# Twelve 2-bit slot types per 32-bit word, kept in engine registers, in a graph transformer block

### What does this kernel compute?

```python
xn = _layernorm(x, axis=-1)
# graph layer, typed products (4 node types)
def _typed_matmul(x, W, node_type):
    all_t = jnp.einsum('ni,tio->tno', x, W)
    return all_t[node_type, jnp.arange(x.shape[0])]
k = _typed_matmul(h, k_linears, node_type)      # q and v likewise
...                                             # q, v through 8 relation matrices; softmax over incoming edges
out = _typed_matmul(agg, a_linears, node_type)
out = jax.nn.sigmoid(skip)[node_type][:, None] * out
...
x = x + graph_layer + mixer
x = x + ffn(_layernorm(x))                      # only the KK = 3124 rows with the highest router score
```

### Which lines change?

`slots` on VectorE no longer makes two rows of 16-bit offsets. It multiplies the type of each slot (0 to 3) with 4^i, i being its place among twelve, and sums each group of twelve into one 32-bit word: five words for 52 slots. TensorE loads the five words into registers before slot 0 of the table stage, and VectorE does the same. From then on `type_of` gives the type of a slot by a shift and a mask on a register, and a product with the stride of the layout gives the offset. TensorE keeps its five registers from the table stage to the output stage, so the second row of offsets, its way through device memory and TensorE's loads in the output loop are gone.

```diff
--- before.py
+++ after.py
@@ -29,6 +29,9 @@
 ACT_AT = (1, 1, 5, 7, 9, 11, 13, 15)
 DVE_AT = (2, 4, 8, 11)
 NTS = (N + T * (P - 1)) // P
+IN_WORD = 12
+WORDS = -(-NTS // IN_WORD)
+assert T == 4
 KQV, KV = 3 * C, 2 * C
 CH = 256
 HALF = CH // P
@@ -270,7 +273,6 @@
     d_tab_rows = d_tab.rearrange("n (r k) -> (n r) k", r=R)
     d_pair = nc.dram_tensor("xl_and_sum", (NTS * P, PAIR), f32)
     d_slots = nc.dram_tensor("slot_nodes", (2, P, NTS), i32)
-    d_wat = nc.dram_tensor("slot_types", (1, NTS), i16)
 
 
     ARENA, E_SIZE = 56272, 5400
@@ -337,6 +339,7 @@
     f_arg = [tiny(H)[0:1, :] for _ in range(2)]
     top = tiny(H)[0:1, :]
     padm = tiny(1)
+    type_words = tiny(WORDS, i32)
 
 
     lo_E, lo_S = lo_R, lo_R + E_SIZE
@@ -385,8 +388,7 @@
     no_node = view(lo, 1); lo += 1
     node_i, from_i = view(lo, NTS, dt=i32), view(lo + NTS, NTS, dt=i32); lo += 2 * NTS
     w_off, w_cmp = view(lo, NTS), view(lo + NTS, NTS); lo += 2 * NTS
-    w_off_i = view(lo, NTS // 2, dt=i16); lo += NTS // 2
-    wa_off_i = view(lo, NTS // 2, dt=i16); lo += NTS // 2
+    w_power, w_parts, w_sums = view(lo, WORDS * IN_WORD), view(lo + WORDS * IN_WORD, WORDS * IN_WORD), view(lo + 2 * WORDS * IN_WORD, WORDS); lo += 2 * WORDS * IN_WORD + WORDS
     own_row = view(lo, NTS); lo += NTS
     assert lo <= lo_S + 3200
 
@@ -479,7 +481,6 @@
     wsel, picked, picked_n, low_part = view(lo, KT), view(lo + KT, KT, dt=i32), view(lo + 2 * KT, KT, dt=i32), view(lo + 3 * KT, KT); lo += 4 * KT
     node_mod, node_div, node_bits = view(lo, NTS), view(lo + NTS, NTS), view(lo + 2 * NTS, NTS, dt=i32); lo += 3 * NTS
     slot_rest = view(lo, NTS, dt=i32); lo += NTS
-    wa_at_i = view(lo, NTS // 2, dt=i16); lo += NTS // 2
     thr, got = view(lo, 1), view(lo + 1, 1); lo += 2
     cand, cntp, reach = (view(lo + i * RADIX, RADIX - 1) for i in range(3)); lo += 3 * RADIX
     ones_bf = view(lo, P // 2, dt=bf16); lo += P // 2
@@ -565,7 +566,7 @@
     out_out, OUT_OUT = rows_in.sems[NGA], ROWS_END + 16 * NTS
     agg_out, AGG_OUT = base_out.sems[5], 16 + 16 * NG
     pair_out, FIRST_OUT, PAIR_OUT = base_out.sems[6], 16 + 16 * FIRST_SETS, 16 + 16 * SLOT_GROUPS
-    slots_in, SLOTS_IN = x_in.sems[5], 16 + 16 * 3
+    slots_in, SLOTS_IN = x_in.sems[5], 16 + 16 * 2
     pk_in, y_out = DmaRing(nc, "pk_in", 2, GT), DmaRing(nc, "y_out", NY, sems=xg_in.sems[0:3], begun=[13 * 16] * 3)
 
     N_WIN = 2 * CG
@@ -627,6 +628,10 @@
     def last_of(g):
 
         return min(NPAIR, (g + 1) * PG) - 1
+
+    def type_of(words, s):
+
+        return (words[s // IN_WORD] >> (2 * (s % IN_WORD))) & (T - 1)
 
     def group_ready(p):
 
@@ -782,10 +787,10 @@
             if s == 0:
                 TE.wait_ge(woff_ready, 1)
                 TE.wait_ge(w_in, 16 * 6)
-            if s % 8 == 0:
+            if s == 0:
                 _, w_at = nc.values_load_multi_w_load_instructions(
-                    w_off_i[0:1, s:min(NTS, s + 8)], engines=[PEENG], min_val=0, max_val=(T - 1) * KQV,
-                    skip_runtime_bounds_check_because="a type is below T")
+                    type_words[0:1, :], engines=[PEENG], min_val=0, max_val=T ** IN_WORD - 1,
+                    skip_runtime_bounds_check_because="a word holds twelve types below T")
             bx, kx = psum.at("xg", s)
             TE.wait_ge(empty[bx], kx)
             TE.wait_ge(kv_weights, s + 1)
@@ -801,7 +806,7 @@
             if k > 1:
                 TE.wait_ge(empty[b], k - 1)
             for c in range(CC):
-                ins = TE.matmul(bank[b][:, 0:C], lhsT=xgT[s % 2][:, c, :], rhs=W[c][:, KV:][:, bass.ds(w_at[s % 8], C)],
+                ins = TE.matmul(bank[b][:, 0:C], lhsT=xgT[s % 2][:, c, :], rhs=W[c][:, KV:][:, bass.ds(type_of(w_at, s) * KQV, C)],
                                 start=c == 0, stop=c == CC - 1)
             ins.then_inc(full[b], 1)
 
@@ -1070,7 +1075,6 @@
                 ins = transpose(bank[b][:, c * P:(c + 1) * P], pairs[:, s, c * P:(c + 1) * P])
             ins.then_inc(full[b], 1)
 
-        TE.wait_ge(slots_in, SLOTS_IN)
         turn_agg(0)
         turn_agg(1)
         TE.wait_ge(wa_scaled, T)
@@ -1126,10 +1130,6 @@
 
         choosing = choice(0)
         for s in range(NTS):
-            if s % 8 == 0:
-                _, wa_at = nc.values_load_multi_w_load_instructions(
-                    wa_at_i[0:1, s:min(NTS, s + 8)], engines=[PEENG], min_val=0, max_val=(T - 1) * CC * C,
-                    skip_runtime_bounds_check_because="a type is below T")
             if s % 2 == 0:
                 b, k = psum.take(XB, "x1", s // 2)
                 if k > 1:
@@ -1140,7 +1140,7 @@
             ba, ka = psum.at("ag", s)
             TE.wait_ge(empty[ba], ka)
             for c in range(CC):
-                ins = TE.matmul(x1_of(s), lhsT=aT[s % NAT][:, c, :], rhs=Wa[:, c * C:][:, bass.ds(wa_at[s % 8], C)], start=False, stop=s % 2 == 1 and c == CC - 1)
+                ins = TE.matmul(x1_of(s), lhsT=aT[s % NAT][:, c, :], rhs=Wa[:, c * C:][:, bass.ds(type_of(w_at, s) * (CC * C), C)], start=False, stop=s % 2 == 1 and c == CC - 1)
             if s % 2:
                 ins.then_inc(full[b], 1)
             if s in (SEEN + 6, SEEN + 9):
@@ -1620,8 +1620,16 @@
                 V.wait_ge(dve_step, t)
                 t = step(V.tensor_tensor(out=w_off, in0=w_off, in1=w_cmp, op=ALU.add))
                 V.wait_ge(dve_step, t)
-            V.tensor_scalar(wa_off_i, w_off, float(CC * C), None, ALU.mult)
-            V.tensor_scalar(w_off_i, w_off, float(KQV), None, ALU.mult).then_inc(woff_ready, 1)
+            by_word = "p (k i) -> p k i"
+            step(V.memset(w_parts, 0.0))
+            for i in range(IN_WORD):
+                t = step(V.memset(w_power.rearrange(by_word, i=IN_WORD)[:, :, i], float(T ** i)))
+            V.wait_ge(dve_step, t)
+            t = step(V.tensor_tensor(out=w_parts[:, 0:NTS], in0=w_off, in1=w_power[:, 0:NTS], op=ALU.mult))
+            V.wait_ge(dve_step, t)
+            t = step(V.tensor_reduce(w_sums, w_parts.rearrange(by_word, i=IN_WORD), AX.X, ALU.add))
+            V.wait_ge(dve_step, t)
+            V.tensor_copy(type_words, w_sums).then_inc(woff_ready, 1)
 
 
         def node_types():
@@ -1728,15 +1736,15 @@
         def kv_weights_of(s):
 
             nonlocal w_at
-            if s % 8 == 0:
+            if s == 0:
                 _, w_at = nc.values_load_multi_w_load_instructions(
-                    w_off_i[0:1, s:min(NTS, s + 8)], engines=[DVEENG], min_val=0, max_val=(T - 1) * KQV,
-                    skip_runtime_bounds_check_because="a type is below T")
+                    type_words[0:1, :], engines=[DVEENG], min_val=0, max_val=T ** IN_WORD - 1,
+                    skip_runtime_bounds_check_because="a word holds twelve types below T")
             if s >= 2:
                 b, k = psum.at("zT", s - 2)
                 V.wait_ge(full[b], k)
             for c in range(CC):
-                ins = V.tensor_copy(Wkv[s % 2][:, c, :], W[c][:, bass.ds(w_at[s % 8], KV)])
+                ins = V.tensor_copy(Wkv[s % 2][:, c, :], W[c][:, bass.ds(type_of(w_at, s) * KQV, KV)])
             ins.then_inc(kv_weights, 1)
 
 
@@ -2460,7 +2468,7 @@
                 G.wait_ge(empty[b], k)
         G.wait_ge(rel_out, 16)
         G.wait_ge(brk_out, 64)
-        G.wait_ge(slots_out, 48)
+        G.wait_ge(slots_out, 32)
         for i in range(NTS - NKQV, NTS):
             G.wait_ge(q_out.sem(i), q_out.done(i))
         for i in LAST_TAB:
@@ -2618,10 +2626,8 @@
 
 
         S.wait_ge(slots_known, 2)
-        S.wait_ge(woff_ready, 1)
         for i, o in enumerate((node_i, from_i)):
             S.dma_start(d_slots[i], o).then_inc(slots_out, 16)
-        S.dma_start(d_wat[:, :], wa_off_i[0:1, :]).then_inc(slots_out, 16)
 
 
         S.wait_ge(edge_rows, 2)
@@ -2762,7 +2768,6 @@
         S.wait_ge(empty[b], k)
         for i, o in enumerate((slot_n, slot_f)):
             S.dma_start(o, d_slots[i]).then_inc(slots_in, 16)
-        S.dma_start(wa_at_i[0:1, :], d_wat[:, :]).then_inc(slots_in, 16)
         for g in range(NG):
             ts = tiles_of(g)
             S.wait_ge(averaged, g + 1)
```

### What did one profiled run look like?

The page is one execution under the profiler, slowest core; times in us unless marked ns, Lnnn a source line. Parts: engine busy times, 40 slices in busy tenths (PEclk is TensorE's granted clock), DMA queues, the critical chain, the costliest instruction groups (busy, mean ns, idle before and its releaser), DMA issues.

```text
span 2136.9 us, 37589 instructions
## 1 busy us (share of the span) xinstructions
PE 1894.5 (89%) x10412; PEld 1437.7 (67%) x10412; DVE 1655.1 (77%) x4094; ACT 1460.7 (68%) x4926; POOL 1198.8 (56%) x1218
## 2 busy tenths in 40 slices
PE   6999998998789999999999998999999973947999
PEld 5865555554577887777778777777777752635666
DVE  8857776655489999989999998998999975876511
ACT  7855555555368888888888887888888873733321
POOL 0033333432777777767777776776777741602565
PEclk9999999999799999999999999999999986967999
DMA  7958789899899999999999999999999926671321
GB/s 236 316 190 324 314 324 299 339 360 385 290 329 304 307 326 310 311 299 305 314 302 317 322 324 298 299 313 286 314 318 317 318 75 198 183 258 48 123 83 51
DMA packets 271463, 583.73 MB, mean 273 GB/s; under 512 B 45078, under 2 KB 185962, under 8 KB 264600
## 3 DMA queue, kind: packets, MB, share of 16 engines
q0 software_dynamic: 93936, 384.51, 51.8%
q1 hardware_dynamic: 177320, 196.82, 28.3%
HBM read 407.81 MB, written 176.99 MB: 274 GB/s over the span
## 4 chain that ended last, share of the span: by engine, by line
PE 61%; DVE 16%; issue 7%; ACT 5%; DMA 4%; POOL 4%; DVEq 2%; SPq 0%; POOLq 0%; ACTq 0%
PE bank L999 11%; PE bank L983 8%; PE bank L818 7%; PE bank L1191 4%; PE bank L797 4%; PE bank L1178 4%; PE bank L879 4%; POOL arena L2477 3%; PE bank L964 3%; ACT arena L1393 3%; PE bank L664 3%; DMA arena<-table,arena 2%; PE bank L1143 2%; PE bank L708 2%; PE bank L720 2%
## 5 line engine op out<-in xcount | busy, mean ns | idle before, releaser
L2477 POOL DMA_INDIRECT arena<-table,arena x880 | 866.1, 984 | 327.0 <-issue 252.0
L1393 ACT ACTIVATE arena<-arena 128x64 f32<-128x64 f32 x3432 | 839.7, 340 | 0.0
L999 PE MATMUL bank<-arena 128*128 128x260 f32 x1760 | 436.8, 391 | 42.7 <-DVE arena L2103 39.7
L999 PEld LDWEIGHTS bank<-arena 128*128 128x128 f32 x1760 | 322.5, 191 | 115.8 <-issue 69.7
L2017 DVE TENSOR_TENSOR arena<-bank,arena 128x512 f32<-128x512 f32 x440 | 300.8, 686 | 88.6 <-PE bank L983 58.0
L983 PE MATMUL bank<-arena 128*128 128x256 bf16 x2640 | 336.7, 276 | 6.9 <-DVE arena L2017 6.9
L983 PEld LDWEIGHTS bank<-arena 128*128 128x128 bf16 x2640 | 259.0, 99 | 63.6 <-DVE arena L2017 8.0
L2027 DVE TENSOR_REDUCE arena<-arena 128x16 f32<-128x1024 f32 x220 | 266.1, 1209 | 0.4 <-issue 0.2
L818 PE MATMUL bank<-arena 64*128 64x512 f32 x832 | 207.2, 613 | 16.1 <-DVE arena L1762 10.8
L1275 ACT COPY arena<-bank 128x512 f32<-128x512 f32 x260 | 148.9, 595 | 82.4 <-PE bank L818 82.0
L2103 DVE TENSOR_TENSOR arena<-arena,bank 128x260 f32 x440 | 184.3, 419 | 11.6 <-PE bank L999 6.7
(11 more groups left out here) (329 smaller groups left out, 3020.9 us busy)
## 6 DMA issues: line engine op xcount, KB each, us to landing
arena<-q_parts SPq DMA_DIRECT2D x440, 192.0 KB
arena<-chunk_rel SPq DMA_DIRECT2D x220, 128.0 KB, 5.5
arena<-table,arena POOLq DMA_INDIRECT x880, 5.2
node_rows<-arena SPq DMA_DIRECT2D x24, 512.0 KB, 6.4
xl_and_sum<-arena SPq DMA_DIRECT2D x3, 3072.0 KB, 11.5
arena<-in_x SPq DMA_DIRECT2D x12, 512.0 KB, 7.6
xn<-arena SPq DMA_DIRECT2D x12, 512.0 KB, 7.8
xT<-arena SPq DMA_DIRECT2D x12, 512.0 KB, 7.9
```

What stands on the lines that cost most here:

```text
L999: ins = TE.matmul(bank[b][:, 0:AW], lhsT=so[p % 2][:, c % 2, j, :], rhs=values_of(c, j), start=j == 0, stop=j == HALF - 1)
L1393: ins = A.activation(seg, seg, ACT.Copy, scale=rows[:, C + h:C + h + 1])
L2477: G.indirect_dma_start(rows_of_pair(p, i % 2 * HALF + j), None, d_tab_rows[0:N * R, :], bass.IndirectOffsetOnAxis(ap=idxE[:, g, j, c:c + 1 ...
```

### How fast was the old version?

| | before |
|---|---|
| time, median of 3 runs | 2138.23 us (2134.6 to 2139.49) |
| the profiled execution's own time | 2138.12 us |
| its span | 2136.9 us |
| TensorE (PE) busy | 1894.5 us, 89% |
| VectorE (DVE) busy | 1655.1 us, 77% |
| ScalarE (ACT) busy | 1460.7 us, 68% |
| GpSimd (POOL) busy | 1198.8 us, 56% |
| chain of waits | PE 61%, DVE 16%, issue 7%, ACT 5%, DMA 4%, POOL 4%, DVEq 2% |
| DMA | 583.73 MB, mean 273 GB/s |
| mean granted TensorE clock | 0.962 of full speed |

### What happened to the run time?

Faster: a run takes 1.1% less time than it did.

The changed kernel takes 2114.01 us (median of 4 runs, 2112.45 to 2118.21) against 2137.97 us before: 24.0 us less, ratio 0.9886 (95% interval 0.9873 to 0.9899). The time lies in the forecast range, and 19 us were forecast.

A forecast was written before the change was run, and what follows sets the result against it. The prediction took the table stage's chain of waits to lie mostly on TensorE, interrupted by VectorE's register loads. Its terms, 16 + 5 + 1 - 1 - 2 = 19 us saved, gave 2119 us, range 2109 to 2132.

The forecast's parts named there:

- Table stage, 16 us: Table stage, about 126 to 528 us: six later offset loads at 4.0 us go, 24 less some 8, saving 16 us.
- other waits near 360 and 490 us: Table stage: loads there stand among other waits and may give less, one about 1.2 us; some 8 us deducted.
- VectorE's load as the cause of that price: Table stage, every eighth slot: VectorE's 3.09 us load delays its copies, so TensorE's products come late, 4.0 us per load.
- Output stage, 5 us, and 1 us from SyncE: Output stage: TensorE's loads, 2.30 us before the first slot plus later gaps, save 5; a transfer leaving SyncE's queue, about 1.
- Arithmetic, 2 us against: Shift, mask and multiply replacing loads add 0.28 us a slot, mostly hidden as the sequencer runs ahead; 2 us charged.
- The rival of the prediction: Arithmetic stands before every product, eight register instructions each: 77 us at worst, half exposed about 2157 us; slower had 0.07.
- VectorE's packing near 32 us, 1 us against: Near 32 us VectorE gets some 17 small instructions while the chain lies on TensorE; 1 us charged.

### Why was the prediction right, and which step in it was not?

The forecast was 2119 us, with 2109 to 2132 as the range; measured were 2114.01 us against 2137.97, ratio 0.9886. **The main cause of the gain is that the register loads in mid-stage are gone**, 12 of them in the table stage and 7 in the output stage. With both engines' loads of the table stage replaced and nothing else, the kernel was 14.6 us faster than before (ratio 0.9932); with those of the output stage alone, 6.2 us (0.9971). Together that is 21 of the 24 us, with an uncertainty of several microseconds.

Point by point:

- *Table stage, 16 us.* The stage got 14.8 us shorter, 11.8 us in a second trace. The estimate was six places at 4.0 us less 8 us for other waits near 360 and 490 us. The six places had about 19.6 us in excess of the usual 7.1 to 7.3 us a slot, 4.4 us less than counted. About 6.6 us came back as a longer wait for a gather of x that follows the gathers of edge windows (9.1 us in the second trace), and about 1.8 us came from other slots. So the deduction was about right, and its cause was in part another one: a wait that grew. With the window gathers spread over four slots the wait stayed: the gather of x was issued 7.3 us earlier in the stage and landed 0.2 us earlier, so it is not GpSimd's issuing that sets it. What does was not tried.
- *VectorE's load as the cause of that price.* This step failed, though the sum stood. The prediction read the chain of waits, which named VectorE's sequencer with 3.09 us, and put the 4.0 us down to it. By that step VectorE's loads alone were worth some 14 to 16 us. With them alone replaced, the kernel got slower (2149.77 us, ratio 1.0036); with TensorE's alone replaced, it was 7.3 us faster (0.9966). In the trace of before, TensorE's own load stood behind VectorE's in the same slot, from 243.4 to 246.7 us, and the chain showed only its end, as 1.69 us of "issue" ahead of the K and V products. The two loads came one after the other. VectorE's alone cost 1.1 to 1.8 us at four of six places (4.1 us at one, nothing at the last); TensorE's alone cost 3.1 to 4.1 us at five of six and 1.7 us at the last, at four of them with another 1.5 to 2.7 us in the slot behind. The sum stood because the 4.0 us were read from the distance of two slots, which holds both loads, and because the change removes both. That it removes both was luck as far as this step goes: the same working would have promised the gain for VectorE's loads alone.
- *Output stage, 5 us, and 1 us from SyncE.* The output loop got 4.9 us shorter and the stretch ahead of its first product 2.6 us (5.0 and 3.2 in the second trace). I had counted the 2.30 us ahead of the first product within the 5 us; the two terms together were 6 us and measured 7.5 (8.2 in the second trace). How the 2.6 us divide between the load and SyncE's shorter queue was not tried apart.
- *Arithmetic, 2 us against.* No cost is to be seen in the table stage, whose undisturbed slots take 7.1 us with the arithmetic as without it. With eight further operations at each use, 832 more on TensorE in the table stage alone, the kernel was 6 to 7 us slower than the changed one. The change itself has 99 more there. The rival of the prediction, eight exposed register instructions per product and 2157 us, is refuted twice: at most one more instruction was made ahead of a product, and even with eight more the kernel stayed at 2122.99 us.
- *VectorE's packing near 32 us, 1 us against.* The first K and V product started 0.8 us later in the profiled run. In four other kernels that make the words besides the offsets it started between 124.8 and 126.1 us, against 125.8 before. So no cost of the packing shows, and the 0.8 us lie within the spread (the second trace of the changed kernel has 126.1).
- *What the forecast fell short by.* Between the two traces the gain is 24.7 us by these stretches, 5.7 more than forecast: the 2 us charged for arithmetic, 1.5 us in the output stage, 3.2 us in the edge stage and the feed-forward net (1.4 and 1.8) and 0.2 us at the packing, less 1.2 us too many in the table stage. This account holds for one pair of traces. Against the second trace of the changed kernel the gain is 21.7 us, with 11.8 us in the table stage, 8.2 us in the output stage and 3.6 us in the edge stage, and with 1.6 us lost in the feed-forward net and 0.3 us at the start. So what the edge stage and the feed-forward net contribute is spread: from its first to its last gather the edge stage varied from 1178 to 1186 us among kernels of this study that leave it as it was, and the feed-forward net took 239.7 us in one trace of the changed kernel and 243.1 us in the other. What is left in both is the output stage, 1.5 to 2.2 us more than forecast, and the 2 us charged for arithmetic.

### What carries over to other kernels?

A register load in the middle of a pipelined stage costs more than its own line in the chain of waits suggests, and two engines that load at the same slot can stand one behind the other: replace both, or the gain may not appear at all. Before a wait is put down to one engine's load, look in the same slot for a load of the engine that waits. Packing small values into few words and unpacking them by register arithmetic pays where the load is exposed (3 to 4 us per place here) and the arithmetic short beside the slot (0.1 us in 7 us). Where the load is nearly hidden, as VectorE's in the edge stage (54 loads of 1.83 us worth 7 us in all at most), the same idea lost 7 to 9 us. Its 632 operations of 45 ns stood before the additions of an engine that was busy about 90% of that stage; that this is why it lost is likely and was not tried apart.

### What did the runs show of the hardware?

- The duration of a register load does not go with the width of the values and varies much with where in the kernel it stands. Eight values took 2.1 us at the start of the table stage and 2.8 to 3.8 us in its middle, 16-bit or 32-bit alike (once 4.6 us on VectorE, with 2.0 us on TensorE in the same slot); in the output loop they took 1.9 us on TensorE, in the edge stage 1.8 us on VectorE. Five took 0.8 us at the start and 1.9 to 2.2 us in the middle.
- The number of values alone does not set it either. At slot 48 four offsets took 2.2 us (TensorE) and 2.1 us (VectorE) and five words 1.3 and 1.1 us, and the last load of the output loop, four offsets, took 3.5 us where six loads of eight took 1.9 us. Why is open.
- The Trainium skill ("Runtime: NRT & Kernel Launch", section "Instruction fetch mechanics") gives about 200 ns a register for loads from device memory, even in bulk. Five words here, from on-chip memory, took 0.16 us each at the start, and eight offsets 0.26 us each. In the middle of the table stage it was mostly 0.35 to 0.47 us, in the edge stage 0.23 us, though the DMA share there was 0.94 and TensorE was busy 94% of the time. The measurement decides, and a busy chip alone does not explain the higher figure.
- TensorE's loads of the table stage took 2.88 us (median) while VectorE loaded in the same slots, and 4.08 us when VectorE no longer did and went on with its copies. Why is not settled; what VectorE did beside it was not varied in any other way.
- Register arithmetic of 36 ns an operation on TensorE is mostly hidden: of some 30 us in 832 operations, with as many on VectorE, 4.5 to 7.5 us showed in the table stage.
- A gather issued 7.3 us earlier in the stage, behind less of GpSimd's own work, landed 0.2 us earlier (18.48 us from issue instead of 11.32). For 12 us around it the DMA engines were occupied (share 0.94 to 1.21) at 41 to 58 GB/s, in the kernel before, the changed one and the one with the windows spread; from 126 to 340 us the mean was 303 GB/s before and 323 after.
